# Recurrent layer with gated FFN on eight cores: table preloads, a third weight buffer, another load order

### Which function is being tuned?

```python
xn = _layernorm(x, axis=-1)                      # x: (4, 4096, 1024) f32
# recurrent part, M = 64, S starts at zero
decay = 0.9 + sigmoid(decay_param) * 0.099
q, k, v = xn @ Wq, xn @ Wk, xn @ Wv
g = sigmoid(xn @ Wg + bg)
S = decay * S + (k_t * g_t)[:, None] * (v_t * g_t)[None, :]   # scan over tokens
out_t = q_t @ S
s = outs @ Wo + bo
# gated FFN, int32 weights, HIDDEN = 3072, scale 1/127
h = silu(xn @ wg.T) * (xn @ wu.T)
g = silu(h @ wd.T)
return x + s * g
```

### What does the change do?

- The ScalarE lists get one-element dummy activations (`s_pre`): Sqrt behind the mean square of a tile, Silu ahead of the wait of `f_e1` and `f_e2`, Sigmoid ahead of the gates, each only when the last such function was another.
- The gate/up weights get three buffers instead of two, and each block comes in two DMAs (gate half, up half) with a semaphore for each.
- The start is issued in another order: x tile 0, gate/up block 0, x tile 1, gate/up block 1, x tile 2, gate/up block 2; pieces 8 and 9 of `pre` (statistics of tile 2, load and square of tile 3) come ahead of `ffn[0]` instead of behind it.
- The square of an x tile is made in two halves with a semaphore value for each; the matmuls on the mean square wait for each half by itself.
- In the second FFN half, `f_e1` rotates over four PSUM tiles instead of two.
- `gf_sb` shares memory with `abig`; the load of `wob` starts after the first three weight casts, and VectorE waits for it before it goes on.

```diff
-        gu_bf = [E_(nc.sbuf_tensor(f"gubf{i}", [128, 2048], BF16)) for i in range(2)]
+        gu_bf = [E_(nc.sbuf_tensor(f"gubf{i}", [128, 2048], BF16)) for i in range(3)]
-        gf_sb = E_(nc.sbuf_tensor("gfsb", [128, D], F32))
+        gf_sb = abig
+        def s_pre(fname):
+            if cur_tset[0] != fname:
+                cur_tset[0] = fname
+                s.wait(S, dummy_last[0])
+                dummy_last[0] = s.op(lambda e, f=fname: e.activation(
+                    out=tscr[:], in_=tscr[:], func=getattr(AF, f)), S, 1)
...
-                         (abig[0:M + 1, :], wob),
...
+        v_w1 = v.op(lambda e: e.tensor_copy(out=wkvg_bf[:, 1024:1280],
+                                            in_=xtmt[1][:, 0:256]), V, 1)
+        s.wait(V, v_w1)
+        s.op(lambda e: e.dma_start(out=abig[0:M + 1, :], in_=wob), dSM, 16)
+        smalls2 = dSM.n
+        v.wait(dSM, smalls2)
         v.op(lambda e: e.tensor_copy(out=wob_bf[:], in_=abig[0:M + 1, :]), V, 1)
...
-            sq_done[ti] = s.op(lambda e, a=xsq_f[ti % 2], b=xstage[p3]:
-                               e.activation(out=a[:], in_=b[:],
-                                            func=AF.Square), S, 1)
+            sq_h = [0, 0]
+            for jh in range(2):
+                sq_h[jh] = s.op(
+                    lambda e, jh=jh, a=xsq_f[ti % 2], b=xstage[p3]:
+                    e.activation(out=a[:, jh * 1024:(jh + 1) * 1024],
+                                 in_=b[:, jh * 1024:(jh + 1) * 1024],
+                                 func=AF.Square), S, 1)
+            sq_done[ti] = tuple(sq_h)
...
             s_msq = s.op(lambda e, o=vtmp[par], a=m_ps:
                          e.activation(out=o[:], in_=a, func=AF.Square), S, 1)
+            s_pre("Sqrt")
...
+            gp2 = hc2 % 3
+            for jh in range(2):
+                g.op(lambda e, hc=hc2, gpar=gp2, jh=jh: e.dma_start(
+                    out=gu_bf[gpar][:, jh * 1024:(jh + 1) * 1024],
+                    in_=wgu[hc][:, jh * 1024:(jh + 1) * 1024]),
+                    (dGUg if jh == 0 else dGU)[gp2], 16)
...
-            p = gsb % 2
+            p = gsb % 2 if half == 0 else gsb % 4
+            DEP = 2 if half == 0 else 4
...
-            if gsb >= 2:
-                if half == 1 and hc == 0:
-                    t.wait(S, s_fs[7])
-                    t.wait(V, v_fin[7])
-                else:
-                    t.wait(S, s_silu[gsb - 2])
-                    t.wait(V, v_h[gsb - 2])
+            if half == 1 and hc == 0:
+                t.wait(S, s_fs[7])
+                t.wait(V, v_fin[7])
+                if nh == 1:
+                    t.wait(V, v_sdone[NCH - 1])
+            elif half == 1 and hc == 1:
+                t.wait(V, v_sdone[NCH - 1])
+            elif gsb >= DEP:
+                t.wait(S, s_silu[gsb - DEP])
+                t.wait(V, v_h[gsb - DEP])
...
-                if idx + 2 < 2 * NHC:
+                if idx + 3 < 2 * NHC:
                     g.wait(T, t_gu_hc[idx])
-                    load_gu(idx + 2)
+                    load_gu(idx + 3)
+            s_pre("Silu")
             s.wait(T, t_gate)
...
+        pre[0]()
         load_gu(0)
+        pre[1]()
+        pre[2]()
         load_gu(1)
-        for fn in pre[:8]:
+        pre[3]()
+        pre[4]()
+        pre[5]()
+        load_gu(2)
+        for fn in pre[6:10]:
             fn()
         ffn[0]()
-        for fn in pre[8:16]:
+        for fn in pre[10:16]:
             fn()
         ffn[1]()
```

More of the change, by code:

```diff
@@ L119, in build_nc @@
         dcy_s = E_(nc.sbuf_tensor("dcy_s", [1, 1], F32))
+        tscr = E_(nc.sbuf_tensor("tscr", [1, 1], F32))
         ld_s = E_(nc.sbuf_tensor("ld_s", [1, 1], F32))
@@ L136, in build_nc @@
         dX = [mk("dXA"), mk("dXB"), mk("dXC")]
-        dGU = [mk("dGU0"), mk("dGU1")]
+        dGU = [mk("dGU0"), mk("dGU1"), mk("dGU2")]
+        dGUg = [mk("dGUg0"), mk("dGUg1"), mk("dGUg2")]
         dWD = mk("dWD")
@@ L147, in build_nc @@
         st8 = {}
-        for dst, src in [(gf_sb[:], wqk),
+        cur_tset = ["setup"]
+        dummy_last = [0]
+        def s_pre(fname):
[4 more added lines that the diff above has]
+                    out=tscr[:], in_=tscr[:], func=getattr(AF, f)), S, 1)
+        for dst, src in [(abig[:], wqk),
                          (xtmt[0][:], wkvg[:, 0:1024]),
                          (xtmt[1][:, 0:256], wkvg[:, 1024:1280]),
-                         (abig[0:M + 1, :], wob),
                          (dec_s[:], dec), (bgs_s[:], bgs)]:
@@ L181, in build_nc @@
         v.wait(dSM, smalls_done)
-        v.op(lambda e: e.tensor_copy(out=wqk_bf[:], in_=gf_sb[:]))
+        v.op(lambda e: e.tensor_copy(out=wqk_bf[:], in_=abig[:]))
         v.op(lambda e: e.tensor_copy(out=wkvg_bf[:, 0:1024], in_=xtmt[0][:]))
-        v.op(lambda e: e.tensor_copy(out=wkvg_bf[:, 1024:1280],
-                                     in_=xtmt[1][:, 0:256]))
+        v_w1 = v.op(lambda e: e.tensor_copy(out=wkvg_bf[:, 1024:1280],
[4 more added lines that the diff above has]
+        v.wait(dSM, smalls2)
         v.op(lambda e: e.tensor_copy(out=wob_bf[:], in_=abig[0:M + 1, :]), V, 1)
         v_wsmall = V.n
+        s.wait(V, v_const)
+        dummy_last[0] = s.op(lambda e: e.activation(
+            out=tscr[:], in_=eps_c[0:1, 0:1], func=AF.Square), S, 1)
         s.wait(dSM, smalls_done)
@@ L303, in lnA_c @@
                      e.matmul(out=o, lhsT=c1024[:], rhs=a, start=st, stop=sp))
-            t.wait(S, sq_done[ti])
+            t.wait(S, sq_done[ti][0])
             for dc in range(NDC):
+                if dc == NDC // 2:
+                    t.wait(S, sq_done[ti][1])
                 last = (lambda e, o=s2_ps,
@@ L419, in sum_prep @@
         def sum_prep():
+            s_pre("Sigmoid")
             s.wait(V, kvgp_evac[NCH - 1])
@@ L648, in load_gu, with f_e1 @@
             hc2 = idx2 % NHC
[L649 to L653, removed]
+            gp2 = hc2 % 3
[4 more added lines that the diff above has]
+                    (dGUg if jh == 0 else dGU)[gp2], 16)
+        def f_e1(half, hc, nh, pos):
             idx = half * NHC + hc
-            gpar = hc % 2
-            gsb = half * 2 * NHC + hc * 2 + nh
-            p = gsb % 2
+            gpar = hc % 3
+            gsb = pos
+            p = gsb % 2 if half == 0 else gsb % 4
+            DEP = 2 if half == 0 else 4
             if nh == 0:
-                t.wait(dGU[gpar], 16 * (idx // 2 + 1))
+                t.wait(dGUg[gpar], 16 * (hc // 3 + 1 + (half * NHC) // 3))
             t.wait(V, apply_done[half * 4 + nh * 2 + 1])
-            if gsb >= 2:
-                if half == 1 and hc == 0:
-                    t.wait(S, s_fs[7])
-                    t.wait(V, v_fin[7])
-                else:
-                    t.wait(S, s_silu[gsb - 2])
-                    t.wait(V, v_h[gsb - 2])
+            if half == 1 and hc == 0:
[8 more added lines that the diff above has]
+                t.wait(V, v_h[gsb - DEP])
             t_gate = None
             for gu in range(2):
+                if gu == 1 and nh == 0:
+                    t.wait(dGU[gpar], 16 * (hc // 3 + 1 + (half * NHC) // 3))
                 o_ps = Gps(p) if gu == 0 else Ups(p)
@@ L693, in f_e1 @@
                 s.wait(V, v_h[gsb - 2])
-            s_silu[gsb] = s.op(lambda e, p=p, a=Gps(p):
-                               e.activation(out=sg_bf[:, p * 512:(p + 1) * 512],
+            sgp = gsb % 2
+            s_silu[gsb] = s.op(lambda e, sgp=sgp, a=Gps(p):
+                               e.activation(out=sg_bf[:, sgp * 512:(sgp + 1) * 512],
                                             in_=a, func=AF.Silu, scale=QS), S, 1)
@@ L698, in f_e1 @@
             v.wait(T, t_gu_sb[gsb])
-            v_h[gsb] = v.op(lambda e, p=p, hc=hc, nh=nh, a=Ups(p):
+            v_h[gsb] = v.op(lambda e, sgp=sgp, hc=hc, nh=nh, a=Ups(p):
                             e.scalar_tensor_tensor(
@@ L702, in f_e1 @@
                                 in0=a, scalar=QS,
-                                in1=sg_bf[:, p * 512:(p + 1) * 512],
+                                in1=sg_bf[:, sgp * 512:(sgp + 1) * 512],
                                 op0=OP.mult, op1=OP.mult), V, 1)
@@ L767, in f_e2 @@
             for dh in range(2):
+                if dh == 0:
+                    s_pre("Silu")
                 s.wait(T, t_dn[dh])
@@ L800, in build_nc @@
         for half in range(2):
-            for hc in range(NHC):
-                for nh in range(2):
-                    ffn.append(lambda half=half, hc=hc, nh=nh: f_e1(half, hc, nh))
+            order = [(hc, nh) for hc in range(NHC) for nh in range(2)]
+            for k, (hc, nh) in enumerate(order):
+                pos = half * 2 * NHC + k
+                ffn.append(lambda half=half, hc=hc, nh=nh, pos=pos:
+                           f_e1(half, hc, nh, pos))
             for nc2 in range(8):
                 ffn.append(lambda half=half, nc2=nc2: f_e2(half, nc2))
+        pre[0]()
         load_gu(0)
+        pre[1]()
```

(6 more changed lines are left out.)

### What does the profiler show before the change?

How to read it: one execution, slowest core, us unless ns; L and a number is a source line. 1 busy time by engine, 2 the same in 40 slices (tenths; PEclk the granted TensorE clock), 3 DMA queues, 4 the chain that set the end, 5 groups by cost and what they waited for, 6 DMA issues and landing times.

```text
span 730.8 us, 8284 instructions; the slowest of 8 cores (725.0 to 730.8 us)
## 1 busy us (share of the span) xinstructions
PE 601.1 (82%) x2939; PEld 287.4 (39%) x2996; DVE 265.4 (36%) x477; ACT 163.6 (22%) x219; POOL 48.0 (7%) x98
## 2 busy tenths in 40 slices
PE   0340949598985698988899999899999999999997
PEld 0220424254542344633343443344444444444443
DVE  2257057577775434353312222221122112112222
ACT  1422154454552102021000110011111111100100
POOL 3010211101000100000000000000000000000000
PEclk9766879899998799999999999999999999999999
DMA  8960696964751322133133131335444344112232
GB/s 166 172 86 2 83 134 95 147 99 78 116 87 20 67 50 39 30 58 58 30 59 106 67 115 59 116 57 87 67 78 87 62 84 81 35 58 85 89 115 87
DMA packets 17832, 58.59 MB, mean 80 GB/s; under 512 B 1985, under 2 KB 2113, under 8 KB 17794
## 3 DMA queue, kind: packets, MB, share of 16 engines
q0 software_dynamic: 12672, 39.85, 33.9%
q1 hardware_dynamic: 4608, 16.78, 6.5%
q10 hardware_dynamic: 514, 1.45, 0.8%
HBM read 89.53 MB, written 8.39 MB: 134 GB/s over the span
## 4 chain that ended last, share of the span: by engine, by line
PE 69%; DVE 11%; issue 8%; DMA 8%; ACT 3%; POOL 1%; DVEq 0%; ACTq 0%; POOLq 0%
PE pb L675 40%; PE pb L741 23%; DMA xstage<-xfm 5%; DVE abig L368 3%; DMA xstage<-xpfm 3%; PE pb L479 2%; DVE wd_bf L372 2%; DVE xn L372 1%; DVE h_bf L700 1%; PE pb L757 1%; ACT gfsb L773 1%; ACT vtmp L337 1%; PE pb L512 1%; PE pb L397 1%; PE pb L309 0%
## 5 line engine op out<-in xcount | busy, mean ns | idle before, releaser
L675 PE MATMUL pb<-xn,gubf 128*128 128x512 bf16 x1495 | 352.0, 392 | 54.5 <-DVE xn L372 33.5
L675 PEld LDWEIGHTS pb<-xn,gubf 128*128 128x128 bf16 x1536 | 152.2, 101 | 241.3 <-issue 80.6
L741 PE MATMUL pb<-wd_bf,h_bf 128*128 128x512 bf16 x752 | 169.0, 379 | 9.5 <-ACT gfsb L773 5.9
L700 DVE SCALAR_TENSOR_TENSOR h_bf<-pb,sgbf 128x512 bf16<-128x512 f32 x96 | 65.9, 690 | 238.2 <-PE pb L675 199.2
L741 PEld LDWEIGHTS pb<-wd_bf,h_bf 128*128 128x128 bf16 x768 | 74.4, 98 | 101.5 <-issue 12.8
L695 ACT ACTIVATE sgbf<-pb 128x512 bf16<-128x512 f32 x96 | 57.2, 596 | 249.2 <-PE pb L675 247.0
L782 DVE TENSOR_TENSOR gfsb<-gfsb,pb 128x512 f32<-128x512 f32 x32 | 22.0, 688 | 138.3 <-ACT gfsb L773 87.1
L650 POOL DMA_DIRECT2D gubf<-wgu x48 | 25.6, 534 | 514.4 <-PE pb L675 374.4
L773 ACT ACTIVATE gfsb<-pb 128x512 f32<-128x512 f32 x32 | 19.2, 599 | 167.0 <-PE pb L741 167.0
L286 ACT ACTIVATE xsqf<-xstage 128x2048 bf16<-128x2048 bf16 x16 | 30.6, 1910 | 50.2 <-DMA xstage<-xpfm 26.7
L368 DVE TENSOR_TENSOR abig<-xstage,msb 128x1024 f32<-128x1024 bf16 x32 | 38.2, 1193 | 1.7
(11 more groups left out here) (86 smaller groups left out, 202.8 us busy)
## 6 DMA issues: line engine op xcount, KB each, us to landing
gubf<-wgu POOLq DMA_DIRECT2D x48, 512.0 KB, 5.1
xtmt<-xtm SPq DMA_DIRECT2D x16, 512.0 KB, 4.1
out<-xtmt SPq DMA_DIRECT2D x16, 512.0 KB, 2.9
wd_bf<-wdt POOLq DMA_DIRECT2D x24, 256.0 KB, 9.6
xstage<-xfm POOLq DMA_DIRECT2D x8, 512.0 KB, 12.5
xstage<-xpfm POOLq DMA_DIRECT2D x8, 512.0 KB, 8.6
gfsb<-wqk ACTq DMA_DIRECT2D x1, 512.0 KB
xtmt<-wkvg ACTq DMA_DIRECT2D x1, 512.0 KB
```

What stands on the lines that cost most here:

```text
L675: e.matmul(out=o, lhsT=gu_bf[gpar][:, gu * 1024 + dc * 128: gu * 1024 + (dc + 1) * 128], rhs=xn[:, dc * N + half * 1024 + nh * 512: dc * N ...
L700: e.scalar_tensor_tensor(out=h_bf[:, hc * 1024 + nh * 512: hc * 1024 + nh * 512 + 512], in0=a, scalar=QS, in1=sg_bf[:, p * 512:(p + 1) * 512],
L741: e.matmul(out=o[:, dh * 512:(dh + 1) * 512], lhsT=h_bf[:, hc * 1024 + nc2 * 128: hc * 1024 + (nc2 + 1) * 128], rhs=wd_bf[:, hc * 1024 + d ...
```

### How long did it take before?

| | us |
|---|---|
| median of 3 runs | 738.18 |
| lowest and highest run | 736.67, 828.31 |
| the profiled execution's own time | 732.49 |
| its span, slowest core (core 4) | 730.8 |
| spans of the eight cores | 725.0 to 730.8 |

### Did it help?

The kernel now needs 2.3% less time.

| | before | after |
|---|---|---|
| median, 10 runs each, us | 736.26 | 719.20 |
| profiled execution's own time | 732.49 | 717.58 |
| its span, slowest core | 730.8 (core 4) | 716.0 (core 5) |
| spans of the eight cores | 725.0 to 730.8 | 708.7 to 716.0 |

The ratio is 0.9773, 95% interval 0.9754 to 0.9792: about 17 us faster. The forecast was 719 us. In two of the ten executions before and one of the ten after, a die or both ran at a lower granted clock and took over 10% longer; the ratio leaves these out.

What follows compares the result with a forecast made beforehand. TensorE is busy 49 to 50 of every 50 us from about 500 us, so only its waits in the first 260 us can move. 6 + 10 + 3 + 1 = 20 us off 738, some lost again: 719 us, range 706 to 731.

Steps and rivals of the forecast that it cites:

- Preloads: Dummies load tables in ScalarE's idle time, hiding nearly all of each 1.283 us load: 14 before square roots, 16 before Silu.
- the k/v waits: TensorE's 20.5 us of waits before the k/v matmuls: eight previous-half tiles shrink by 1.28 us each, 10 us.
- the waits for h: TensorE's 14.8 us of waits for h in the first 260 us: perhaps 3 us off through hidden table loads.
- Silu loads: 16 table loads before Silu, 1.283 us each; ScalarE idled 37.7 us before them, so a dummy hides nearly all.
- Opening: Start of the kernel: earlier x loads 2 us, a square of 1.55 us and two table loads of 1.28 us, together 6 us.
- the statistics of tile 2 ahead of the first group: Square and statistics of tiles 3 and 2 before the first gate/up group: 1.55 us of the square leave the chain.
- sooner x tiles start the first group sooner: In the opening x0 goes first and x1 passes one weight load: about 3.5 us, counted as 2 us.
- The delay by the output-projection load: At the start VectorE waits for the later-loaded output-projection weights, taking back part of the 3.5 us from earlier x loads.
- more DMA instructions: More gate/up DMA instructions cost GpSimd some 26 us, off the path.
- the x loads cannot come sooner: Some of the 20 us sum is lost again to x loads that cannot come sooner.
- Second half: Half 1 has no table loads; the start of it may give 1 us.
- The rival to slower: Output-projection load queues 9.6 us, stopping VectorE; smaller packets stretch 12.7 us of x waits: about 748 us; over 2% slower: 0.05.

### Why was the prediction right?

**The main cause.** The table loads for Sqrt, 1.283 us each, stood on the chain statistics, variance, square root, reciprocal, normalised tile, k/v matmuls. A dummy activation behind the mean square loads the table while ScalarE would otherwise wait for VectorE's variance. With nothing but the preloads (Sqrt, Silu and Sigmoid) the old kernel went from 735.0 to 719.1 us; with the Sqrt preload alone from 736.0 to 725.0; with everything but the preloads it took 733.0, against 735.0. VectorE's wait for the square roots fell from 29.2 to 11.9 us.

**Preloads, forecast 15.6 us (10 in the k/v waits, 3 in the waits for h, two loads in the opening), measured 14.7.** The mechanism and the sum were right, the split was not. The 10 us came from eight waits of 20.5 us that would each shrink by 1.28: they shrank to 14.4 us with the preloads alone, 6.1 less (20.5 to 13.9 on the mean of the cores). Some waits closed before a whole load's length was gone, since TensorE had its own matmuls to run. The stage around them lost 6.6 us. The stage before it, with the waits for h, lost 2.0, the opening 1.8. These three are 10.4 us, 5 short of the forecast; 3.6 of them turned up in places the sum had not: 2.1 us between the q/k passes and the first down projection, where Sigmoid and Silu tables are loaded around the two gates (1.1 us of it is idle time of TensorE, 1.0 a higher granted clock), and 1.5 us in the second half, where there is no table load at all and only the clock differs. So the closeness of 14.7 to 15.6 is in part luck: some 2.5 us of it is clock that nobody forecast, and it fills the place of k/v waits that did not shrink.

**Silu loads.** The forecast counted them with the Sqrt loads because ScalarE idled longer ahead of them, 37.7 us against 29.9. That idle time was no measure of their worth. Of the 37.7 us, 36.5 stood ahead of four loads outside the run of tiles; the other twelve loads stood at most 0.8 us behind the activation ahead of them, so that the dummies had almost nothing to move. In the tiles they run while VectorE normalises the tile for over 6 us, and h is needed only after that. With all sixteen left in place, the kernel reached the q/k matmuls just as early (235.9 us, and 236.2 with all preloads). The Trainium skill, "ScalarE: Activation LUTs", section "What ACT_TABLE_LOAD costs", gives 1283 ns for a load and about 1380 ns of drain beside it. The trace agrees with the 1283 ns; the drain does not show, since in the kernel before a Silu load starts at 185.79 us, 0.02 us behind the end of the square root ahead of it, and the next activation starts at 187.09, 0.02 us behind the load.

**Opening, forecast 6 us (2.6 of them table loads), measured 4.3 to the second gate/up group on the mean of the cores.** The step that held was the statistics of tile 2 ahead of the first group: the second group came 3.3 us sooner behind the first. The step that failed was that sooner x tiles start the first group sooner. The second x tile did come sooner: where VectorE does not stand still for the output-projection load, ScalarE squares it at 23.4 us against 27.2 before (means of the cores). But the third tile, with as many bytes ahead of it in the queue, is squared at 35.3 us against 33.5 before, and ScalarE squares it before it makes the mean square of the second. Before, VectorE was busy with the first tile until 39.0 us and lost nothing by that; after, it waits 0.91 us there, and the first group starts only 1.0 us sooner. Why the third tile lands later is not shown. The delay by the output-projection load, priced at part of 3.5 us, cost little for the same reason: without it the statistics began 6.1 us sooner, VectorE waited 3.39 us for the third tile instead of 0.91, and the kernel took 717.7 us.

**Given back.** The parts of the change other than the preloads lost about half of their lead at once: alone they are 2.3 us ahead of the kernel before at the second group and 1.3 us at the first k/v matmul. The forecast called more DMA instructions a cost of GpSimd, off the path. This step failed. GpSimd is busy for 50.9 us with 96 of them and for 25.6 with 48, and some of these issues stand right ahead of x loads on the chain that ended last: 2.2 us of it from 60 to 160 us, and 1.1 with one DMA a block. With one DMA a block the change takes 716.4 us instead of 719.2. The transfers of the x tiles themselves were no longer with the split (10.1 us from issue to landing, 10.2 without). That the x loads cannot come sooner was the right warning. The new opening order is worth 4.3 us within the changed kernel (723.5 without it), and most of that repays what other parts cost.

**Second half, forecast 1 us, measured 2.6.** The stage fell from 170.0 to 167.3 us. It has two parts. Without the preloads it is 169.0 and with the preloads alone 168.5, so 1.0 to 1.2 us belong to the third buffer and the four PSUM tiles, which no run separates. The other 1.5 to 1.6 us is the clock of its first microseconds, told below.

**The rival to slower** needed the output-projection load to hold up the chain and the smaller packets to stretch the x waits. VectorE did stand still for the load, for 7.8 us, but behind it waited for the third x tile in any case. The split did cost some 3 us, by GpSimd's issues as far as the trace shows, far too little against 14.7.

**The total.** The forecast of 719 us met 719.2 with terms that missed both ways: too much for the k/v waits and the start of the first group, nothing for the clock in the second half and for GpSimd on the path. The main term and its mechanism were right; the last microsecond is luck.

### What carries over to other kernels?

Where an engine loads a table, ask who waits for the result and not how long the engine idled before the load: the 14 Sqrt loads were worth 10 to 13 us, the 16 Silu loads, with more idle time ahead of them, nothing measurable while the tiles were normalised. And look how such idle time is spread: nearly all of it stood ahead of four of the sixteen. A one-element dummy activation in the idle time before the data comes hides such a load. And before splitting a DMA for an earlier start, look whether its queue, or the engine that issues it, is what others wait for: here the halves cost some 3 us, each issue took GpSimd 0.53 us ahead of loads that others waited for, and no wait for gate/up weights stood in the trace.

### What did the runs show that was not expected?

At the start of the second half TensorE has waited 2.43 us for VectorE in every kernel, behind the same down projection. In the kernel before, the clock granted next is the lower level, 1.2 GHz, for the first microseconds; in the kernel after it stays at 2.4. Windows of 5 us from just behind the wait, before and after (PE busy, count, ..., clock):

```profile
470.00:475.00 5.00, 5.00 (x17) 1.95 (x16) 0.21 (x1) 0.60 (x1) 0.00 (x0) 0.66 0.60 210
```

```profile
457.00:462.00 5.00, 5.00 (x24) 2.23 (x23) 0.69 (x1) 0.60 (x1) 0.00 (x0) 1.00 0.58 211
```

17 matmuls against 24 in the same time, 1.5 us. It goes by kernel and not by core: the clock from 440 to 500 us is 0.97 on all eight cores of the kernel before, of the change without preloads and of the Sqrt preload alone, and 1.00 on all eight with all preloads alone, with the change and with its other three variants, which all have the preloads. The wait ahead of it and the work before it look the same in all of them (95.9 us for the down projection, at full clock), and each kernel has one profiled execution, so what decides it is left open. Nobody should count on this part of the gain.
